# Three instead of two of 25 columns per group picked by TensorE, columns interleaved, 68-wide rows in the pieces

**Profiler page.** The page is one execution under the profiler, slowest core; times in us unless marked ns, Lnnn a source line. Parts: engine busy times, 40 slices in busy tenths (PEclk is TensorE's granted clock), DMA queues, the critical chain, the costliest instruction groups (busy, mean ns, idle before and its releaser), DMA issues. The chain is left out here.

```text
span 12104.4 us, 101312 instructions
## 1 busy us (share of the span) xinstructions
PE 7451.0 (62%) x33423; PEld 4115.3 (34%) x33423; DVE 5995.9 (50%) x6201; ACT 2618.5 (22%) x2519; POOL 8961.9 (74%) x9383
## 2 busy tenths in 40 slices
PE   4555555444444467777777777735777777777772
PEld 3444444333333333333333333322333333333331
DVE  5555554111111256656565656534666566666664
ACT  1222221221222122222222222212222222222221
POOL 6777777777777767777777777767777777777775
PEclk7666666555555578888888888857888888888886
DMA  5333333333333122222222222212222222222222
GB/s 135 81 81 78 78 81 77 80 81 77 79 81 78 32 61 63 65 62 66 62 66 62 66 62 66 62 45 48 63 65 63 66 63 66 63 65 63 65 63 65
DMA packets 517923, 830.16 MB, mean 69 GB/s; under 512 B 306825, under 2 KB 311532, under 8 KB 508890
## 3 DMA queue, kind: packets, MB, share of 16 engines
q0 software_dynamic: 299968, 326.02, 15.1%
q10 hardware_dynamic: 75996, 339.90, 7.2%
q1 hardware_dynamic: 141918, 163.77, 6.0%
HBM read 471.99 MB, written 361.81 MB: 69 GB/s over the span
## 5 line engine op out<-in xcount | busy, mean ns | idle before, releaser
L1392 POOL DMA_INDIRECT work<-att_table,idx x5750 | 5461.8, 950 | 1796.1 <-issue 1752.7
L766 POOL DMA_INDIRECT work<-relu_table,idx x3125 | 2963.6, 948 | 961.4 <-issue 952.5
L808 PE MATMUL psum<-work,ident 128*128 128x512 f32 x1000 | 746.3, 902 | 1760.0 <-DMA work<-relu_table,idx 1760.0
L941 DVE TENSOR_TENSOR_SCAN work<-work,psum 128x1664 f32<-128x1664 f32 x125 | 452.6, 3621 | 2642.9 <-ACT psum L841 2642.9
L1411 PE MATMUL psum<-h_nodes,dst_hi 128*128 128x504 bf16 x6000 | 1746.8, 462 | 12.1 <-DVE dst_hi L1480 12.1
L1402 PE MATMUL psum<-ident,chunk_tmp 128*128 128x128 f32 x1000 | 305.5, 461 | 2102.7 <-DVE chunk_tmp L1475 2102.7
L1411 PE MATMUL psum<-h_nodes,dst_lo 128*128 128x504 bf16 x6000 | 1315.9, 376 | 0.0
L802 PE MATMUL psum<-w_edge,stream 65*128 65x64 f32 x6250 | 1054.0, 345 | 172.2 <-ACT psum L841 172.2
L802 PEld LDWEIGHTS psum<-w_edge,stream 65*128 65x128 f32 x6250 | 1015.0, 257 | 332.5 <-ACT psum L841 330.9
L1524 DVE TENSOR_TENSOR psum<-work,psum 128x1700 f32<-128x1700 f32 x250 | 810.2, 3241 | 480.0 <-ACT work L1436 480.0
L1411 PEld LDWEIGHTS psum<-h_nodes,dst_hi 128*128 128x128 bf16 x6000 | 715.4, 119 | 974.8 <-issue 555.3
(11 more groups left out here) (254 smaller groups left out, 7435.8 us busy)
## 6 DMA issues: line engine op xcount, KB each, us to landing
edge_rows<-work ACTq DMA_DIRECT2D x250, 900.0 KB, 3.7
stream<-in_edge_attr SPq DMA_DIRECT2D x125, 800.0 KB
edge_sums<-work ACTq DMA_DIRECT2D x125, 800.0 KB, 3.3
work<-att_table,idx POOLq DMA_INDIRECT x5750, 2.5
work<-relu_table,idx POOLq DMA_INDIRECT x3125
work<-adst_edges SPq DMA_DIRECT2D x250, 50.0 KB
work<-att_table SPq DMA_DIRECT2D x2, 3528.0 KB, 14.9
adst_edges<-work ACTq DMA_DIRECT2D x1, 6250.0 KB
```

The costliest lines, as they stand in the source:

```text
L766: pool.indirect_dma_start(rows_g[k][:, t, :], None, m.relu_table, bass.IndirectOffsetOnAxis(m.idx[:, q, t:t + 1], 0)).then_inc(gathered[k] ...
L808: last_one = nc.tensor.matmul(proj[:, (t - lo) * D:(end - lo) * D], m.ident[:, :], rows_g[k][:, t:end, :].rearrange("p g c -> p (g c)"), s ...
L941: nc.vector.tensor_tensor_scan(sums[k].rearrange("p c g -> p (c g)"), keeps.rearrange("p c g -> p (c g)"), terms.rearrange("p c g -> p (c ...
L1392: pool.indirect_dma_start(rows_g[k][:, t, :], None, m.att_table, bass.IndirectOffsetOnAxis(m.idx[:, q, t:t + 1], 0)).then_inc(gathered[k], 16)
```

**Starting point.**

- time, median of 3 runs: 12,103.59 us (12,098.7 to 12,104.62)
- profiled execution, its own time: 12,106.36 us
- its span: 12,104.4 us
- busy: GpSimd (POOL): 8,961.9 us, 74%
- busy: TensorE (PE): 7,451.0 us, 62%
- busy: VectorE (DVE): 5,995.9 us, 50%
- busy: ScalarE (ACT): 2,618.5 us, 22%
- gathers of the attention stages, L1392: 5,750 = 2 x 125 x 23

**Computes.**

```python
h = (x @ W.T).reshape(n, H, C)                         # H, C = 4, 16
a_src = jnp.einsum('nhc,hc->nh', h, a_s)
alpha = jax.nn.leaky_relu(a_src[src] + a_dst[dst] + a_edge, 0.2)
amax = jax.ops.segment_max(alpha, dst, num_segments=n)
ex = jnp.exp(alpha - amax[dst])
den = jax.ops.segment_sum(ex, dst, num_segments=n)
alpha = ex / den[dst]
out = jax.ops.segment_sum(alpha[:, :, None] * h[src], dst, num_segments=n)
```

**Change tried.** Three columns instead of two are picked by TensorE, so 22 are gathered. On both TensorE and VectorE the order becomes column by column: after a column is taken, the next group's one-hot column in the same buffer is made, and the lanes of the next group are spread behind the first pick of a group. In the pieces the row is 68 wide: each head's score is put in the place of its one. VectorE reads the scores of the picked columns from there, and then writes the ones back.

```diff
-PICKS = 2
+PICKS = 3
 FEW = G - PICKS
...
-        n = PIECES * ROW
-        return v[:, J.start * n:J.stop * n].rearrange("p (j s c) -> p j s c", s=PIECES, c=ROW)
+        n = PIECES * ACC
+        return v[:, J.start * n:J.stop * n].rearrange("p (j s c) -> p j s c", s=PIECES, c=ACC)
...
-            nc.scalar.activation(self.rest_of(J), self.table[:, J, :], ACT.Copy)
-            nc.scalar.activation(m.pieces(J)[:, :, 0, :], self.table[:, J, :], ACT.Copy).then_inc(self.first_piece, 1)
+            rest = self.rest_of(J).rearrange("p j (h c) -> p j h c", h=H)
+            table = self.table[:, J, 0:ACC].rearrange("p j (h c) -> p j h c", h=H)
+            first = m.pieces(J)[:, :, 0, :].rearrange("p j (h c) -> p j h c", h=H)
+            for to in (rest, first):
+                nc.scalar.activation(to[:, :, :, 0:C], table[:, :, :, 0:C], ACT.Copy)
+            nc.scalar.activation(rest[:, :, :, C], self.table[:, J, ACC:ROW], ACT.Copy)
+            nc.scalar.activation(first[:, :, :, C], self.table[:, J, ACC:ROW], ACT.Copy).then_inc(self.first_piece, 1)
...
-            def pick(g):
-                for c in range(PICKS):
-                    pe.wait_ge(hot_ready, PICKS * g + c + 1)
...
+            def pick(g, c):
+                pe.wait_ge(hot_ready, PICKS * g + c + 1)
+                for b in range(RUNS):
+                    pieces = m.pieces(slice(b * RUN, (b + 1) * RUN))
+                    for piece in range(PIECES):
+                        done = nc.tensor.matmul(ps_rows[c], hots[c][:, b, :], pieces[:, :, piece, :],
+                                                start=b == 0 and piece == 0, stop=b == RUNS - 1 and piece == PIECES - 1)
+                done.then_inc(picked, 1)
+
+            def body(g, more=True):
+                pick(g, 0)
+                if more:
+                    spread_lane(g + 1)
+                for c in range(1, PICKS):
+                    pick(g, c)
...
-                    spread_lane(2 * i + k + 1)
-                    pick(2 * i + k)
-            pick(2 * PAIRS)
+                    body(2 * i + k)
+            body(2 * PAIRS, more=False)
...
             def body(q, g, i, ahead=2):
                 k, n = q % 2, 2 * i + q // 2
-                take_picked(k, g)
-                if ahead > 0:
-                    make_hot(g + 1)
+                for c in range(PICKS):
+                    take_picked(k, g, c)
+                    if ahead > 0:
+                        make_hot(g + 1, c)
...
-                nc.vector.tensor_tensor(raw, rows_g[k][:, :, ACC:ROW].rearrange("p g h -> p h g"), edge_term, ALU.add)
+                by_edge = rows_g[k][:, 0:FEW, ACC:ROW].rearrange("p g h -> p h g")
+                by_pick = rows_g[k][:, FEW:G, 0:ACC].rearrange("p g (h c) -> p h g c", h=H)[:, :, :, C]
+                nc.vector.tensor_tensor(raw[:, :, 0:FEW], by_edge, edge_term[:, :, 0:FEW], ALU.add)
+                nc.vector.tensor_tensor(raw[:, :, FEW:G], by_pick, edge_term[:, :, FEW:G], ALU.add)
...
+                nc.vector.memset(by_pick, 1.0)
+                dve.drain()
                 dve.wait_ge(exps_ready, g + 1)
```

More of the change, by code:

```diff
@@ L202, in run_hots @@
         spare = self.one_hot[:, :, :, :].rearrange("p s g c -> p (s g c)")
-        at = (NJ - CUT) * PIECES * ROW
+        at = (NJ - CUT) * PIECES * ACC
         return [v.rearrange("p (b e) -> p b e", e=P) for v in (self.dst_hi[:, 0:n], self.dst_lo[:, 0:n], spare[:, at:at + n])][0:PICKS]
@@ L1113, in rest_of @@
     def rest_of(self, J):
-        return self.rest[:, 0:width(J) * ROW].rearrange("p (j c) -> p j c", c=ROW)
+        return self.rest[:, 0:width(J) * ACC].rearrange("p (j c) -> p j c", c=ACC)
     def split_scalar(self, act):
@@ L1335, in attention_edges @@
     args = take(2, H, W)
-    chosen = take(RUN, ROW)
+    chosen = take(RUN, ACC)
     terms = m.psum[:, 0:ACC * W].rearrange("p (c g) -> p c g", c=ACC)
@@ L1341, in attention_edges @@
     ps_lane = m.psum[:, 2048:2048 + PICKS * P].rearrange("p (c e) -> p c e", c=PICKS)
-    ps_rows = [m.psum[:, 2560 + c * 512:2560 + c * 512 + RUN * ROW].rearrange("p (r c) -> p r c", r=RUN) for c in range(PICKS)]
+    ps_rows = [m.psum[:, 2560 + c * 512:2560 + c * 512 + RUN * ACC].rearrange("p (r c) -> p r c", r=RUN) for c in range(PICKS)]
     src_v = m.src.bitcast(U32).rearrange("(p f) -> p f", p=P)
@@ L1475, in lane_of, with make_hot, take_picked @@
                 nc.vector.tensor_copy(lane, along(m.pick_run[:, bass.ds(g, 1), :].rearrange("p g c -> p (g c)"), 2, P)).then_inc(lane_ready, 1)
-            def make_hot(g):
+            def make_hot(g, c):
                 dve.wait_ge(spread, g + 1)
[L1479 to L1490, removed]
+                nc.vector.tensor_tensor(hots[c], along(ps_lane[:, c, :], 1, RUNS), along(m.run_of[:, :], 2, P),
+                                        ALU.is_equal).then_inc(hot_ready, 1)
+            def take_picked(k, g, c):
+                dve.wait_ge(picked, PICKS * g + c + 1)
+                mask = m.pick_mask[:, bass.ds(g, 1), c * RUN:(c + 1) * RUN].rearrange("p g r -> p (g r)")
+                nc.vector.tensor_tensor(chosen, ps_rows[c], along(mask, 2, ACC), ALU.mult)
+                dve.drain()
+                nc.vector.tensor_reduce(rows_g[k][:, FEW + c, 0:ACC], chosen.rearrange("p r c -> p c r"), AX.X, ALU.add)
+                dve.drain()
             def body(q, g, i, ahead=2):
                 k, n = q % 2, 2 * i + q // 2
-                take_picked(k, g)
-                if ahead > 0:
-                    make_hot(g + 1)
+                for c in range(PICKS):
+                    take_picked(k, g, c)
+                    if ahead > 0:
+                        make_hot(g + 1, c)
                 if ahead > 1:
@@ L1530, in _ @@
             lane_of(0)
-            make_hot(0)
+            for c in range(PICKS):
+                make_hot(0, c)
             lane_of(1)
```

**Outcome.** Run time went down by 2.7%.

The changed kernel takes 11,776.33 us (median of 4 runs, 11,754.14 to 11,778.25) against 12,104.1 us before: a ratio of 0.9726 with a 95% interval of 0.9709 to 0.9743, 328 us less. The forecast was 11,800 us, with a range of 11,770 to 11,960, so the time lies 6 us above the lower end of the range. The profiled execution, 11,754.14 us, is the fastest of the four; the other three took 11,775.89 to 11,778.25 us.

What follows compares the result with a forecast made beforehand. The prediction took GpSimd's gather descriptor work to bound the attention edge stages: 250 x 1.255 = 314 us off 12,104.1 us, with some 10 us added for tails and strided copies, gave 11,800 us, range 11,770 to 11,960.

Steps and rivals of the forecast that it cites:

- GpSimd bounds the attention stages at 1.255 us a gather, so 250 groups give 314 us: Two edge stages of attention: GpSimd stays the limit, and one gather fewer per group saves 250 x 1.255 = 314 us.
- TensorE needs about 27 us and just fits: Per group, 126 matmuls of 476 columns take 25.3 us, lane spreading at most 1.8 us; fits under GpSimd's 27.6 us.
- VectorE's added work of under 5 us fits into 7.9 us of waiting: Per group, one more comparison (2.0 us), multiply and reduce (1.06 us for the reduce) and small operations fit VectorE's gather wait.
- The interleaving has each one-hot column ready before TensorE needs it: In each attention group, the column-by-column order lets the next hot columns be ready before TensorE needs them; no size given.
- Some 10 us more for longer tails and strided copies: Some 10 us added to the forecast time for longer tails and the strided copies that build the pieces.
- Slower, if each group still paid 2.4 us for TensorE's lower clock: First 24 matmuls still pay 2.4 us per group: TensorE needs 29.5 us, kernel ends near 12,260 us; chance of slower 0.08.

**Why the prediction was right.**

The cause of the gain is the one gather per group that GpSimd no longer issues. With that gather left out alone, nothing else changed, the kernel took 11,757.9 us, 316.5 us less than the 12,074.4 us of the kernel before on the same chip. With the rest of the change and all 23 gathers it took 12,066.6 us there. The whole change, on another chip, took 11,755.3 against 12,072.9 us, 317.6 us less. A gather that is left out takes its transfer with it, so that the price is GpSimd's issuing and not the transfer rests on the traces: GpSimd issues without waiting for another engine, and the DMA engines are busy 0.28 of the stage.

- *GpSimd bounds the attention stages at 1.255 us a gather, so 250 groups give 314 us.* Right. With two picks in the new order a gather took (5,433.3 + 1,795.8) / 5,750 = 1.257 us over both stages, 314 us for 250; the measured gains are 316.5 us for the gather alone and 317.6 us for the whole change, and 328 us in the first timing.
- *TensorE needs about 27 us and just fits.* Right, with room: without waiting it needs 26.26 us, the time of a group when a further gather was left out and TensorE had no gap, and in the changed kernel it waits 77.4 / 73 = 1.06 us a group. A matmul of 476 columns takes (10,036.11 - 10,031.23) / 24 = 0.203 us, not the 0.201 scaled by columns. The six matmuls that spread the lanes take 10,040.43 - 10,039.77 = 0.66 us and not 1.8, because the clock no longer falls before them: with three picks in the order of before, where they stand behind a wait of 8.4 us, the same six took 1.44 us. For matmuls at full clock the Trainium skill (TensorE: Matmul & The Clock Gate, section "Wait — 56ns, not 53.3ns?") gives the columns at 2.4 GHz and about 2.5 ns. By that, as an estimate, 504 columns take 0.2125 us, which is what the trace shows, and 476 columns 0.2008, where the trace shows 0.203.
- *VectorE's added work of under 5 us fits into 7.9 us of waiting.* Right: 2.8 us of waiting are left, in a group that is 1.4 us shorter, so VectorE gained about 7.9 - 2.8 - 1.4 = 3.7 us of work.
- *The interleaving has each one-hot column ready before TensorE needs it.* Nearly: TensorE waits that 1.06 us for the first one of each group. It was decisive all the same, and the prediction gave it one sentence. With three picks in the order of before (all three columns taken, then all three one-hot columns made) the kernel took 14,254.9 us: 8.4 us of waiting on VectorE come into every group, and TensorE's 37.55 us replace GpSimd's 27.5 as the period.
- *Some 10 us more for longer tails and strided copies.* This term failed: it put the forecast at 11,800 where the sum alone said 11,790, and no run shows it. Between the last gather of the edge stages and the end lie 229.9 us before and 227.2 us after, and with two picks, where tails and copies are the changed kernel's and 23 gathers are kept, the time was 7.8 us under before.
- *Slower, if each group still paid 2.4 us for TensorE's lower clock.* It did not come: the granted clock is 1.00 through the stage, with idling down to 1 us a group. With three picks in the order of before it did come, 1.9 us a group, behind a wait of 8.4 us, but the wait was the larger part of the loss. The prediction's price for being wrong, 12,260 us, counted the clock and left the wait out.

The narrower rows gave no time at 22 gathers: with rows of 72 the kernel took 11,756.6 us, TensorE busy without a gap and level with GpSimd. They are the room in which another gather can go: with 21 gathers and rows of 68 it took 11,455.8 us, GpSimd and TensorE both at 26.26 us a group. What the narrower rows are worth there was not tried with rows of 72. By an estimate it is nearly all of those 299.5 us, since with rows of 72 TensorE took 10,048.23 - 10,020.79 = 27.44 us a group without a gap. That a fourth column could be picked does not follow from it, since TensorE has no time left.

The first timing's gain, 328 us, is 14 us above the sum of 314. The gathers of its two profiled executions, which differ by 352 us, show where such an excess comes from; first before, then after, each with the message stage's gathers, which the change leaves alone:

```profile
L1392 POOL DMA_INDIRECT work<-att_table,idx x5750 | 5461.8, 950 | 1796.1 <-issue 1752.7 <-DMA idx<-src_ordered 43.4
L766 POOL DMA_INDIRECT work<-relu_table,idx x3125 | 2963.6, 948 | 961.4 <-issue 952.5 <-DVEq L882 8.9
L1397 POOL DMA_INDIRECT work<-att_table,idx x5500 | 5196.7, 945 | 1719.4 <-issue 1674.5 <-DMA idx<-src_ordered 43.9 <-DVE psum L1538 0.9
L766 POOL DMA_INDIRECT work<-relu_table,idx x3125 | 2957.1, 946 | 960.9 <-issue 952.0 <-DVEq L882 8.8
```

A gather of the attention stages took 1.262 us before and 1.257 after. So 250 gathers less are 316 us, the lower price of the other 5,500 some 26 us, and the message stage 7 us. The lower price does not need the change: the kernel before with one gather left out had 0.946 us of busy time a gather as well, on another chip. Why the price differs between executions stays open, and the three slower runs of the changed kernel left no profile.

**What to carry to other kernels.**

When one engine works through equal instructions and waits for no other engine, the price of one of them times the number removed is the gain, as long as each of the others still fits under the new period; so add up each one's full period, waits on other engines included, and not its busy time alone. Work that is moved to an engine with idle time fits only if the round trip between the engines is taken apart too: here the order decided between 0.973 and about 1.18 of the old time. Before making an operation on another engine cheaper, look whether that engine sets the period.

**What was not expected of the hardware.**

- 28 columns fewer saved 0.009 us a matmul, from 0.2125 to 0.203 us, where 28 columns alone, at 2.4 GHz, would give 0.012; the narrower matmul has about 2.5 ns more beside its columns, and no run says why.
- GpSimd's busy time for the same gather moved between the profiled executions before and after, from 0.948 to 0.946 us on the mean in the message stage and from 0.950 to 0.945 us in the attention stages. Over all gathers that is some 30 us, more than the 24 us between the fastest and the slowest of the changed kernel's four runs.
- GpSimd issued its gathers at 1.251 us each beside a TensorE that was busy all the time and a VectorE that was busy 82% (1,388.75 of 1,700 us), and at 1.255 us in the kernel before, where both had less to do; more work of the others did not slow it.
